# Cell positions by pairs of columns, gathers ahead of their one-hots, layer 1's one-hots on VectorE, and stores that wait a group later

## The chip, the cores and the metric

One NeuronCore of one Trainium2 chip runs one program. The metric is the device time of one execution in microseconds (us). The time before is the median of 3 executions, and a trace of one more execution is what the rows below are taken from.

## The reference

Four layers of a graph network over N = 3125 nodes of D = 256 features and E = 50000 edges, each followed by a mixture of experts; each half is added to x:

```python
x = x + L0_gnn(layernorm(x), edge_attr_64, edge_weight1, src, dst, ...)
x = x + L0_moe(layernorm(x), ...)          # 8 experts, two per node
x = x + L1_gnn(layernorm(x), edge_index, edge_attr_16, ...)
x = x + L1_moe(layernorm(x), ...)
x = x + L2_gnn(...);  x = x + L2_ffn(...)
x = x + L3_gnn(layernorm(x), edge_index, edge_attr_128, ...)
x = x + L3_moe(layernorm(x), ...)

# L0_gnn, by edge, summed over its source node
Wij = (ssp(rbf @ Wf1 + bf1) @ Wf2 + bf2) * dist_cut
m = segment_sum(h[idx_j] * Wij, idx_i, n)
# L1_gnn: attention with 4 heads of 64; x_l, x_r are two maps of x
e = leaky_relu(x_l[src] + x_r[dst] + ea @ W_e, 0.2)
logits = einsum('ehc,hc->eh', e, att)
a = exp(logits - segment_max(logits, dst)[dst])
out = segment_sum(x_l[src] * a[..., None], dst) / segment_sum(a, dst)
# L3_gnn: the same with one head of 256
```

## The kernel before

The stages follow each other: `layer_0`, `edge_means`, `l1_gnn`, `l1_ffn`, `l2_gnn`, `l2_ffn`, `l3_gnn`, `l3_ffn`. Each writes out its own work for every engine, in program order, with semaphores between the engines. A name in the trace begins with its stage (`l0n`, `l0e`, `l0fg`, `l1e`, `l3e`, ...).

**Numbering and scattering the edges (l0n).** Edges are regrouped by node, so that 128 edges of a tile fall on 128 nodes at most. `CellNumbering` works out where each edge goes: 390 columns of 128 edges, in 30 groups of 13. For a column VectorE makes a one-hot (L530), TensorE makes running counts of the cells in one half of PSUM (three matmuls, L686 to L688), and VectorE takes the edge's own count out of it (L604). A column's matmuls wait until the column two before has been taken (`taken`), and a take waits for its own column's matmuls (`run_ready`); so there is one signal each way per column, over two PSUM banks. GpSimd (POOL) meanwhile waits for a group's positions (L611), copies them and the records (L738, L740), and issues 13 indirect DMAs that scatter the records (L744).

**Edge batches (l0e, l1e, l3e).** A batch is 4 tiles of 128 edges; there are 110 batches. `Gather` loads a batch's records, makes integer indices of the far nodes (`idx`) and one-hots of the near nodes (`onehot`, 128x512), and gathers the far nodes' rows by 4 indirect DMAs on POOL (L966). The gather waits for `hot_ready` and for `rows_free`, with 5 buffers of rows. `skewed` (L1004) writes a loop in which each step of a turn works on the batch of that turn, or, with a lag, on one of some turns before: five turns are one body. In `l0e` and `l3e` VectorE makes indices and one-hots (`mark_nodes`, L923); in `l1e` POOL makes them (a cast, L991, and four compares, L993).

**Attention (gat_edges: l1e with 4 heads, l3e with 1).** A turn of VectorE in `l1e` is, in program order: the tile maxima of each head (L2810, "units"), the running maximum (L2820 to L2832), join (L3049, PSUM plus gathered rows) and bend (L3054, the leaky relu) of two pairs of tiles, then the fall of the logits below the maximum (L2837, L2840), the first pair's totals (L2853, four instructions, one for each head), the logits (L3076, sums over a head), and the second pair's totals. POOL multiplies the bent sums by the attention vector (L3071) between the bend and the sums, two batches behind its gathers. ScalarE takes exponents (L2935) and weighs the gathered rows by them (L2944, L2946), which frees them (`rows_free`). TensorE turns the logits and the one-hots round (L2888, L2873) and sums (L2899).

**Experts (l0fg, l1fg, l3fg).** `moe_groups` walks over groups of 256 rows (32, 32 and 16 of them). POOL stores a group's output (L2483), waits for it to land, and only then frees its buffer (`y_free`); there are two such buffers. In `l0fg` POOL also scatters three columns of records for each group in front of its store (the records by destination, L738 to L744).

## Time and profile before

| what | us |
|---|---|
| median of 3 executions (7917.30 to 7920.55) | 7918.61 |
| the profiled execution, its own time | 7906.11 |
| its span from the first to the last instruction | 7904.6 |
| around the span (7906.11 - 7904.6) | 1.5 |

The mean granted TensorE clock of the profiled execution is 0.809 of full speed. The profiled execution took 12.5 us less than the median. The trace gives each instruction's engine, line of the kernel, operation, tiles, start and duration, and what ended the idle time before it. Several views are used: sums over a stretch of the span by engine, groups of instructions by line, the waits by what ended them, and the instructions of one engine in order of time. A name of a releaser can be that of another tile which shared a semaphore or a buffer.

### The profile page before, as it was taken

Reading aid. Unit: us, or ns where it says so; the run is one execution under the profiler, and the core shown is the slowest. Engines: PE = TensorE matmul, PEld = TensorE weight load, DVE = VectorE, ACT = ScalarE, POOL = GpSimd, SP = SyncE. Lnnn points to the kernel's source line nnn. Section 1 sums busy time; section 2 is a strip of 40 time slices with the busy share of each in tenths; the row PEclk is TensorE's granted clock in tenths of the full one; section 3 lists DMA queues with packets and bytes.
Section 4 is the critical chain, followed back from the end, with each engine's and each line's share of the span. In section 5 each row is a group of like instructions: output and inputs, shape, how many; then the busy total and the mean of one; then the engine's idle time right before and its main releaser. Section 6 shows DMA issues by size and latency. Waiting matters only on the chain. (4 is left out here: it accounts for less than half of the span.)

```text
span 7904.6 us, 122980 instructions
## 1 busy us (share of the span) xinstructions
PE 5484.5 (69%) x25542; PEld 4082.6 (52%) x25543; DVE 4414.0 (56%) x14744; ACT 2671.7 (34%) x7622; POOL 3178.5 (40%) x3961
## 2 busy tenths in 40 slices
PE   3333488888626486777777288876998996677665
PEld 2112256555524485555555156653656774555554
DVE  6334666666411357998998488874432115555613
ACT  0000255555301242555555011112532333555411
POOL 2665255555554304777776300003310002555312
PEclk7555699999758558999998599997997997777777
DMA  8111133333336331222222355543430003444343
GB/s 327 43 42 35 55 91 92 91 93 90 85 108 177 82 69 51 58 58 57 57 57 45 53 179 176 173 161 112 133 92 13 12 8 83 109 109 113 68 138 118
DMA packets 843805, 734.18 MB, mean 93 GB/s; under 512 B 405868, under 2 KB 742310, under 8 KB 843250
## 3 DMA queue, kind: packets, MB, share of 16 engines
q1 hardware_dynamic: 634722, 375.09, 17.2%
q0 software_dynamic: 124736, 296.50, 13.3%
q10 hardware_dynamic: 84176, 60.72, 2.3%
q8 instruction: 58, 0.95, 0.0%
q14 instruction: 113, 0.93, 0.0%
HBM read 519.10 MB, written 215.01 MB: 93 GB/s over the span
## 5 line engine op out<-in xcount | busy, mean ns | idle before, releaser
L966 POOL DMA_INDIRECT l3e_rows<-table,l3e_idx x440 | 423.3, 962 | 1048.3 <-DVE l3e_onehot L923 903.1
L966 POOL DMA_INDIRECT l0e_rows<-table,l0e_idx x440 | 429.6, 976 | 467.3 <-DVE l0e_onehot L923 342.3
L2888 PE MATMUL l1e_ps_row<-net_ident,l1e_logit 128*128 128x128 f32 x1760 | 312.1, 328 | 297.0 <-DVE l1e_logit L3076 283.6
L966 POOL DMA_INDIRECT l1e_rows<-table,l1e_idx x440 | 434.0, 986 | 197.5 <-issue 93.0
L2899 PE MATMUL l3e_ps_s<-l3e_weighted,l3e_onehot 128*128 128x257 f32 x880 | 340.4, 552 | 230.0 <-ACT l3e_weighted L2946 104.6
L2944 ACT ACTIVATE l1e_weighted<-l1e_rows,l1e_power 128x64 f32<-128x64 f32 x1760 | 463.2, 334 | 14.8 <-ACT l1e_power L2935 6.8
L1213 PE MATMUL l0e_ps_w<-l0e_wf,l0e_hidT 128*128 128x256 f32 x1760 | 452.5, 415 | 1.6 <-DVE l0e_hidT L1149 1.6
L1213 PEld LDWEIGHTS l0e_ps_w<-l0e_wf,l0e_hidT 128*128 128x128 f32 x1760 | 356.4, 208 | 153.1 <-issue 99.0
L2888 PEld LDWEIGHTS l1e_ps_row<-net_ident,l1e_logit 128*128 128x128 f32 x1760 | 243.0, 166 | 369.2 <-issue 306.7
L744 POOL DMA_INDIRECT records_by_src<-l0n_rec_src,l0n_pos_at_src x390 | 375.1, 962 | 134.6 <-issue 112.9
L686 PE MATMUL l0n_cell_ps<-l0n_cell_hot,l0n_cell_before 128*128 128x175 bf16 x390 | 128.2, 329 | 393.5 <-DVE l0n_cell_posf L604 220.4
L2899 PEld LDWEIGHTS l3e_ps_s<-l3e_weighted,l3e_onehot 128*128 128x128 f32 x880 | 228.1, 275 | 311.8 <-issue 141.9
L2810 DVE CUSTOM_DVE_ANT_0 l1e_masked<-l1e_ps_row,l1e_outside 128x256 f32<-128x256 f32 x880 | 331.4, 421 | 98.6 <-PE l1e_ps_row L2888 96.6
L1203 PE MATMUL l0e_ps_h<-l0e_rbfT,l0e_wf 64*128 64x512 f32 x440 | 256.0, 708 | 147.4 <-remote 65.4
L2169 DVE SCALAR_TENSOR_TENSOR l1f_total<-l1f_total,l1f_keep_now,l1fg_ps_n 128x512 uint16<-128x512 uint16 x384 | 286.8, 747 | 105.3 <-PE l1fg_ps_n L2160 104.9
L604 DVE CUSTOM_DVE_ANT_0 l0n_cell_picked<-l0n_cell_hot,l0n_cell_ps 128x175 f32<-128x175 bf16 x390 | 128.3, 335 | 388.8 <-remote 276.2
L2010 DVE SCALAR_TENSOR_TENSOR net_x<-l2fe_ps_y,l2f_mix,net_x 128x256 f32 x200 | 96.7, 484 | 425.2 <-PE l2fe_ps_y L1937 359.6
L2483 POOL DMA_DIRECT2D outputs<-l1fg_y x32 | 23.0, 718 | 763.0 <-DVE l1fg_y L2443 763.0
L1158 DVE TENSOR_TENSOR l0e_shifted<-l0e_ps_w,l0e_bf 128x512 f32<-128x512 f32 x220 | 152.1, 691 | 311.2 <-issue 256.6
L2408 ACT ACTIVATE l1fg_hT<-l1fg_ps_h,l1fg_b_cols 128x256 f32<-128x256 f32 x256 | 107.6, 471 | 635.3 <-PE l1fg_ps_h L2355 635.3
L3071 POOL TENSOR_TENSOR l1e_e<-l1e_e,l1x_att 128x512 f32<-128x512 f32 x220 | 279.2, 1272 | 97.6 <-DVE l1e_e L3054 93.3
L1973 ACT ACTIVATE l2fe_hT<-l2fe_ps_h,l2fe_own,l2fe_own 128x320 f32<-128x320 f32 x320 | 197.6, 618 | 313.9 <-PE l2fe_ps_h L1925 313.9
(746 smaller groups left out, 15703.8 us busy)
## 6 DMA issues: line engine op xcount, KB each, us to landing
counts<-l1f_total ACTq DMA_DIRECT2D x384, 128.0 KB
l1fg_w_in<-in_L_ffn_W SPq DMA_DIRECT2D x32, 1024.0 KB
l1fg_w_out<-in_L_ffn_W SPq DMA_DIRECT2D x32, 1024.0 KB
records_by_dst<-l0n_blank_dst SPq DMA_DIRECT2D x1, 32560.0 KB
l3e_rec<-records_by_dst SPq DMA_DIRECT2D x110, 296.0 KB
l2d_counts<-counts SPq DMA_DIRECT2D x208, 128.0 KB, 3.0
l2d_counts<-counts POOLq DMA_DIRECT2D x192, 128.0 KB, 2.9
l3fg_w_in<-in_L_ffn_w SPq DMA_DIRECT2D x16, 1024.0 KB
```

The lines of the kernel that those rows point to most:

```text
L744: pool.indirect_dma_start(to.records, bass.IndirectOffsetOnAxis(self.pos_at[b][:, j:j + 1], 0), at(self.rec[b], j, to.width), None).then_i ...
L966: pool.indirect_dma_start(at(self.rows[b], k, self.width), None, self.table, bass.IndirectOffsetOnAxis(self.idx[b][:, k:k + 1], 0)).then_i ...
L1158: dve.tensor_tensor(tiled(at(shifted, k, 2 * D), D), tiled(ps_w[:, k, 0:2 * D], D), bf2[:, :].unsqueeze(1).to_broadcast([P, 2, D]), ALU.ad ...
L1203: pe.matmul(ps_h[:, c, :], wf1[:, c * P:(c + 1) * P], rbfT[b][:, :], start=True, stop=True)\
L1213: ins = pe.matmul(ps_w[:, k, m * D:(m + 1) * D], hidT[b][:, c * WIDE + (2 * k + m) * P:c * WIDE + (2 * k + m + 1) * P], at(wf2, c, D), sta ...
L1973: act.activation(hT[l][:, m * GROUP + half * PART:m * GROUP + (half + 1) * PART], ps_h[:, c % 4, 0:PART], func, bias=own[l][0][:, m:m + 1] ...
L2169: dve.scalar_tensor_tensor(self.total[slot][:, :], self.total[slot - 1][:, :], self.keep_now[b][:, u:u + 1], ps, ALU.mult, ALU.add)\
L2810: ins = dve.tensor_tensor_reduce(at(masked, side * 2 + h - h0, PAIR), at(ps_row[:, side, :], h - h0, PAIR), at(outside[b], k, PAIR), 1.0, ...
L2888: ins = pe.transpose(ps_row[:, side, lo:lo + P], logit[b][:, c:c + 1].to_broadcast([P, P]), net.ident[:, :])
L2899: ins = pe.matmul(ps_s[:, k, 0:W], at(g.onehot[b], m, P), at(weighted, m, W), start=m == 2 * k, stop=m > 2 * k)
L2944: act.activation(out[:, h, 0:each], g.rows[b][:, lo:lo + each], ACT.Copy, scale=power[b][:, m * heads + h:m * heads + h + 1])
L3071: pool.tensor_tensor(e, e, self.att[:, :].unsqueeze(1).to_broadcast([P, 2, D]), ALU.mult).then_inc(self.times_att, 1)
```

## The change

- **l0n:** TensorE and VectorE signal each other once for two columns. Columns lie in two halves of each of the two banks, so that four are held; where a group of 13 ends inside a pair, a semaphore `odd_taken` covers the copy of its positions.
- **Gather:** the old `hot` is split in `find` (indices, signal `idx_ready`) and `hot` (one-hots, signal `hot_ready`). The gather waits for `idx_ready` only. `find` stands first in VectorE's turn, and `hot` comes one turn later.
- **l0e:** VectorE's one-hots, hidden layer, messages and sums come one turn later.
- **l1e:** POOL makes no indices and one-hots; VectorE does, with `find` and `hot`. The multiplies come three batches after the gathers, and VectorE's other steps one turn later.
- **Totals with 4 heads:** per pair one product of the old totals with the shrink factors (broadcast over 65 columns), then one sum with PSUM, in place of four instructions.
- **Stores:** POOL no longer waits for a store right after it; it waits for the store of the group before, in front of the next one.

```diff
@@ CellNumbering
+    def run_ps(self, j):
+        return self.ps[:, j // 2 % 2, j % 2 * 256:j % 2 * 256 + CELLS]
...
             for c in range(self.COLUMNS):
-                side = (b * self.COLUMNS + c) % 2
-                dve.wait_ge(self.run_ready, g * self.COLUMNS + c + 1)
-                dve.tensor_tensor_reduce(self.picked[side][:, 0:CELLS], self.hot[b][:, c * KEYS:c * KEYS + CELLS],
-                                         self.ps[:, side, 0:CELLS], 1.0, 0.0, ALU.mult, ALU.add,
-                                         self.posf[b][:, c:c + 1]).then_inc(self.taken, 1)
+                j = g * self.COLUMNS + c
+                if j % 2 == 0:
+                    dve.wait_ge(self.run_ready, j // 2 + 1)
+                ins = dve.tensor_tensor_reduce(self.picked[j % 4][:, 0:CELLS], self.hot[b][:, c * KEYS:c * KEYS + CELLS],
+                                               self.run_ps(j), 1.0, 0.0, ALU.mult, ALU.add, self.posf[b][:, c:c + 1])
+                if j % 2:
+                    ins.then_inc(self.taken, 1)
+                elif c == self.COLUMNS - 1:
+                    ins.then_inc(self.odd_taken, 1)
...
-            pe.wait_ge(self.taken, j + 1)
+            if j % 2 == 0:
+                pe.wait_ge(self.taken, j // 2 + 1)
...
@@ Gather
     def gather_batch(self, pool, q, b):
-        pool.wait_ge(self.hot_ready, q + 1)
+        pool.wait_ge(self.idx_ready, q + 1)
         pool.wait_ge(self.rows_free, q + 1)
...
+    def find(self, eng, q, i, b):
         eng.wait_ge(self.rec_loaded[b], i * 16 + 16)
+        eng.tensor_copy(self.idx[b][:, :], self.column(b, self.placed.far)).then_inc(self.idx_ready, 1)
+
+    def hot(self, eng, q, i, b):
         eng.wait_ge(self.hot_free, q + 1)
...
         mark_nodes(eng, self.net, self.onehot[b], self.column(b, self.placed.near)).then_inc(self.hot_ready, 1)
...
@@ l0_gnn_edges
-            skewed(dve, (0, lambda q, i, b: g.hot(dve, q, i, b)), (2, message), (1, hide), (3, add))
+            skewed(dve, (0, lambda q, i, b: g.find(dve, q, i, b)), (1, lambda q, i, b: g.hot(dve, q, i, b)),
+                   (3, message), (2, hide), (4, add))
...
@@ moe_groups
+                if not isinstance(g, int) or g:
+                    pool.wait_ge(stored[1 - b], (i + b) * 16)
+                    pool.sem_inc(y_free, 1)
                 pool.wait_ge(y_ready, (g + 2) * TILES)
                 pool.sem_inc(pool_tick, 1)
                 pool.dma_start(to.outputs[bass.ds(g * SLICE, SLICE), :].rearrange("(t p) d -> p t d", p=P),
                                tiled(y[b][:, :], D)).then_inc(stored[b], 16)
-                pool.wait_ge(stored[b], i * 16 + 16)
-                pool.sem_inc(y_free, 1)
...
@@ gat_edges
-                    for h in range(heads):
-                        own = slice(h * (each + 1), (h + 1) * (each + 1))
-                        ins = dve.scalar_tensor_tensor(total[k][:, own], total[1 - k][:, own], shrink[b][:, k * heads + h:k * heads + h + 1],
-                                                       ps_s[:, k, own], ALU.mult, ALU.add)
-                    ins.then_inc(total_ready, 1)
-                return 4, step
...
+                    dve.tensor_tensor(by_head(total[k][:, :], each + 1), by_head(total[1 - k][:, :], each + 1),
+                                      at(shrink[b], k, heads).unsqueeze(2).to_broadcast([P, heads, each + 1]), ALU.mult)\
+                        .then_inc(total_shrunk, 1)
+                    dve.wait_ge(total_shrunk, n + 1)
+                    dve.tensor_tensor(total[k][:, :], total[k][:, :], ps_s[:, k, 0:W], ALU.add).then_inc(total_ready, 1)
+                return 5, step
...
-            early, middle, late, hot = ((2, lambda q, i, b, part=part: part(dve, q, i, b)) for part in logits.vector_steps())
-            ends = ((3, fall), add(0), late, add(1)) if UNITS > 1 else (late, (0, hot[1]), (3, fall), add(0), add(1))
-            skewed(dve, *units[:UNITS + 1], (3, raise_first), *units[UNITS + 1:], early, (3, raise_second), middle, *ends)
+            early, middle, late, find, hot = ((lag, lambda q, i, b, part=part: part(dve, q, i, b)) for lag, part in
+                                              zip((3, 3, 3, 0, 1), logits.vector_steps()))
+            ends = (hot, (4, fall), add(0), late, add(1)) if UNITS > 1 else (late, hot, (4, fall), add(0), add(1))
+            skewed(dve, find, *units[:UNITS + 1], (4, raise_first), *units[UNITS + 1:], early, (4, raise_second), middle, *ends)
...
@@ L1Logits
-        skewed(pool, (0, lambda q, i, b: self.g.hot(pool, q, i, b, self.pool_tick)), (0, lambda q, i, b: self.g.gather_batch(pool, q, b)),
-               (2, lambda q, i, b: self.multiply(pool, q)))
+        skewed(pool, (0, lambda q, i, b: self.g.gather_batch(pool, q, b)), (3, lambda q, i, b: self.multiply(pool, q)))
```

Where the order of instructions changes is seen in three pieces of the two programs. First, TensorE in `l0n`, the first four columns' running counts before (the three matmuls of a column are L686, L687 and L688; `l0n_cell_taken` is VectorE's signal):

```order
L686 MATMUL l0n_cell_ps<-l0n_cell_hot,l0n_cell_before 128x175 [waits l0n_cell_taken,l0n_cell_hot_ready,l0n_cell_upto_ready]
L687 MATMUL l0n_cell_ps<-l0n_cell_upto_high,l0n_cell_ident 128x175
L688 MATMUL l0n_cell_ps<-l0n_cell_upto_low,l0n_cell_ident 128x175
L686 MATMUL l0n_cell_ps<-l0n_cell_hot,l0n_cell_before 128x175 [waits l0n_cell_taken]
L687 MATMUL l0n_cell_ps<-l0n_cell_upto_high,l0n_cell_ident 128x175
L688 MATMUL l0n_cell_ps<-l0n_cell_upto_low,l0n_cell_ident 128x175
L686 MATMUL l0n_cell_ps<-l0n_cell_hot,l0n_cell_before 128x175 [waits l0n_cell_taken]
```

and the same place now:

```order
L698 MATMUL l0n_cell_ps<-l0n_cell_hot,l0n_cell_before 128x175 [waits l0n_cell_taken,l0n_cell_hot_ready,l0n_cell_upto_ready]
L699 MATMUL l0n_cell_ps<-l0n_cell_upto_high,l0n_cell_ident 128x175
L700 MATMUL l0n_cell_ps<-l0n_cell_upto_low,l0n_cell_ident 128x175
L698 MATMUL l0n_cell_ps<-l0n_cell_hot,l0n_cell_before 128x175
L699 MATMUL l0n_cell_ps<-l0n_cell_upto_high,l0n_cell_ident 128x175
L700 MATMUL l0n_cell_ps<-l0n_cell_upto_low,l0n_cell_ident 128x175
L698 MATMUL l0n_cell_ps<-l0n_cell_hot,l0n_cell_before 128x175 [waits l0n_cell_taken]
```

Every second column's wait is gone. Second, VectorE at the end of a steady turn of `l1e` and the start of the next, before (L3054 is the second bend, L2810 the next turn's first unit):

```order
L3054 SCALAR_TENSOR_TENSOR l1e_e<-l1e_e 128x512
L2837 TENSOR_TENSOR l1e_power<-l1e_logit,l1e_ps_top 128x16
L2840 TENSOR_SCALAR l1e_power<-l1e_power 128x16
L2853 SCALAR_TENSOR_TENSOR l1e_total<-l1e_total,l1e_shrink,l1e_ps_s 128x65 x4
L3076 TENSOR_REDUCE l1e_logit<-l1e_e 128x8 x2
L2848 REGISTER_ALU
L2853 SCALAR_TENSOR_TENSOR l1e_total<-l1e_total,l1e_shrink,l1e_ps_s 128x65 x4
L2805 ISA
L2810 ISA l1e_masked,l1e_tile_top<-l1e_ps_row,l1e_outside 128x256
```

and now (the same steps are L3075 and L2824; L937 is the one-hots, L1003 the indices, L2869 the product and L2873 the sum of the totals):

```order
L3075 SCALAR_TENSOR_TENSOR l1e_e<-l1e_e 128x512
L1006 REGISTER_ALU
L937 TENSOR_TENSOR l1e_onehot<-net_columns,l1e_rec 128x512
L2851 TENSOR_TENSOR l1e_power<-l1e_logit,l1e_ps_top 128x16
L2854 TENSOR_SCALAR l1e_power<-l1e_power 128x16
L2869 TENSOR_TENSOR l1e_total<-l1e_total,l1e_shrink 128x260
L2873 TENSOR_TENSOR l1e_total<-l1e_total,l1e_ps_s 128x260
L3097 TENSOR_REDUCE l1e_logit<-l1e_e 128x8 x2
L2869 TENSOR_TENSOR l1e_total<-l1e_total,l1e_shrink 128x260
L2873 TENSOR_TENSOR l1e_total<-l1e_total,l1e_ps_s 128x260
L1003 CAST l1e_idx<-l1e_rec 128x4
L2819 ISA
```

The turn has the one-hots and the indices more, and four instructions for the totals in place of eight. Third, POOL in a steady turn of `l1e` now (L981 is the gather, L3092 the multiply; the cast and the compares that stood ahead of the gather are gone):

```order
L981 DMA l1e_rows<-table,l1e_idx 128x256 x4
L3090 ISA
L3092 TENSOR_TENSOR l1e_e<-l1e_e,l1x_att 128x512
L3090 REGISTER_ALU
L3092 TENSOR_TENSOR l1e_e<-l1e_e,l1x_att 128x512
```

The multiplies still stand behind the gather, and belong to a batch three turns older than it.

## Rows read from the trace of the kernel before

**Rows 1.** Sums over stretches: length, busy us by engine, clock, DMA share, GB/s.

```profile
128.00:730.00 602.00, 219.09 (x1170) 113.99 (x1170) 208.00 (x1199) 0.00 (x0) 364.59 (x427) 0.50 0.22 66
...
914.00:2008.00 1094.00, 942.58 (x3524) 647.85 (x3524) 673.51 (x1325) 556.75 (x990) 649.04 (x836) 0.91 0.35 90
2319.00:2588.00 269.00, 169.70 (x640) 134.34 (x640) 46.98 (x97) 28.14 (x65) 124.80 (x188) 0.82 0.60 174
3039.00:4346.00 1307.00, 947.85 (x5280) 757.05 (x5280) 1145.59 (x3970) 746.02 (x3081) 984.35 (x1210) 0.91 0.22 56
```

**Rows 2.** Waits in l0n, 128 to 730: total us, times, longest.

```profile
DVE l0n_cell_picked L604 <- remote: 276.2, 85, 5.3
POOL l0n_rec_src L738 <- DVE l_pos_src L611: 220.5, 15, 125.0
```

**Rows 3.** L0n in order of time: start, us, engine, line, operation.

```profile
401.32 0.96 POOL L744 DMA_INDIRECT records_by_src<-l0n_rec_src,l0n_pos_at_src  x1 [0.30 <-issue]
...
401.74 0.35 PE L688 MATMUL l0n_cell_ps<-l0n_cell_upto_low,l0n_cell_ident 78*128 78x175 bf16 x1
...
406.72 0.34 DVE L604 CUSTOM_DVE_ANT_0 l0n_cell_picked<-l0n_cell_hot,l0n_cell_ps 128x175 f32<-128x175 bf16 x1 [2.35 <-remote]
```

**Rows 4.** Waits in l0fg, 2330 to 2580 us.

```profile
DVE l0fg_y L2443 <- POOLq L2486: 83.7, 25, 7.1
...
POOL l0fg_rec_dst L738 <- DMA outputs<-l0fg_y: 82.7, 29, 4.1
```

**Rows 5.** POOL in l0fg in order of time.

```profile
2446.67 0.19 POOL L738 COPY l0fg_rec_dst<-l_meta_dst 128x12 f32 x1 [2.54 <-DMA outputs<-l0fg_y]
...
2451.38 0.76 POOL L2483 DMA_DIRECT2D outputs<-l0fg_y  x1
2454.59 0.19 POOL L738 COPY l0fg_rec_dst<-l_meta_dst 128x12 f32 x1 [2.46 <-DMA outputs<-l0fg_y]
```

**Rows 6.** The profile's costliest groups: the store of layer 1's groups.

```profile
L2483 POOL DMA_DIRECT2D outputs<-l1fg_y x32 | 23.0, 718 | 763.0 <-DVE l1fg_y L2443 763.0
```

**Rows 7.** Groups by line in l1e, 3039 to 4346 us.

```profile
L2810 DVE CUSTOM_DVE_ANT_0 l1e_masked<-l1e_ps_row,l1e_outside 128x256 f32<-128x256 f32 x880 | 331.4, 421 | 98.6 <-PE l1e_ps_row L2888 96.6
...
L3054 DVE SCALAR_TENSOR_TENSOR l1e_e<-l1e_e 128x512 f32<-128x512 f32 x220 | 291.1, 1323 | 3.8
...
L993 POOL TENSOR_SCALAR l1e_onehot<-net_columns,l1e_rec 128x128 f32<-128x128 f32 x440 | 258.6, 599 | 0.0
...
L3049 DVE TENSOR_TENSOR l1e_e<-l1e_ps_x,l1e_rows 128x512 f32<-128x512 f32 x220 | 150.3, 683 | 17.9 <-DMA l1e_rows<-table,l1e_idx 17.9
```

**Rows 8.** VectorE in l1e in order of time.

```profile
3704.18 2.48 DVE L3054 SCALAR_TENSOR_TENSOR l1e_e<-l1e_e 128x512 f32<-128x512 f32 x1
3706.58 0.16 DVE L2837 TENSOR_TENSOR l1e_power<-l1e_logit,l1e_ps_top 128x16 f32<-128x16 f32 x1
...
3706.97 0.86 DVE L2853 SCALAR_TENSOR_TENSOR l1e_total<-l1e_total,l1e_shrink,l1e_ps_s 128x65 f32<-128x65 f32 x4
3707.74 1.27 DVE L3076 TENSOR_REDUCE l1e_logit<-l1e_e 128x8 f32<-128x512 f32 x2
...
3718.03 0.16 DVE L2837 TENSOR_TENSOR l1e_power<-l1e_logit,l1e_ps_top 128x16 f32<-128x16 f32 x1
```

**Rows 9.** POOL in l1e in order of time.

```profile
3704.81 1.29 POOL L3071 TENSOR_TENSOR l1e_e<-l1e_e,l1x_att 128x512 f32<-128x512 f32 x1
...
3711.39 1.03 POOL L966 DMA_INDIRECT l1e_rows<-table,l1e_idx  x1 [0.82 <-POOL l1e_onehot L993]
```

**Rows 10.** ScalarE in l1e, the last weighing of a batch.

```profile
3711.42 0.20 ACT L2946 ACTIVATE l1e_weighted<-l1e_power 128x4 f32<-128x4 f32 x1
```

**Rows 11.** Groups by line in l3e, 6660 to 7400 us.

```profile
L923 DVE TENSOR_TENSOR l3e_onehot<-net_columns,l3e_rec 128x512 f32<-128x512 f32 x99 | 68.0, 687 | 0.0
```

**Rows 12.** Waits in l3e, 6660 to 7400 us.

```profile
DVE l3e_power L2837 <- DMA l2d_counts<-counts: 139.8, 33, 7.0
```

43 lines of the change are left out of this document (25 added, 18 removed).

## The prediction

> **What bounds the kernel now.** No engine is busy all the time; each stage has its own limit, so I first read the sums over stretches, then the waits inside each stage that the change touches, then single rows in order of time. [rows 1] show four stretches. In l0n, 128 to 730 us, no engine is at its limit: VectorE is busy 208 of 602 us and POOL 365. In l0e TensorE is busy 943 of 1094 us. In l0fg nothing is: TensorE 170 of 269 us, DMA share 0.60. In l1e VectorE is busy 1146 of 1307 us and is the bound. So the questions are which signal l0n and l0fg wait for, and what VectorE's turn in l1e is made of.
>
> In l0n, [rows 2] show VectorE waiting 276.2 us in 85 waits for a column's counts, with a releaser that the trace calls remote. [rows 3] show one of them: a column's last matmul ends at 401.74 + 0.35 = 402.09, and its take starts at 406.72, 4.6 us later, while POOL issues one scatter after another (0.96 us each, 0.30 between). It is the right column: a take is followed by the matmuls of the column two further on, so the matmuls at 401.74 belong to the second take after the one at 401.07. POOL in its turn waits 220.5 us for positions, 125.0 of them once, at the start [rows 2].
>
> In l0fg, [rows 4] show POOL waiting 82.7 us in 29 waits for its own store to land, and VectorE 83.7 us for POOL to free a buffer. [rows 5] show the period: POOL's copy at 2446.67 and the next at 2454.59, 7.92 us, of which the last 2.46 are this wait.
>
> In l1e a turn, from fall to fall, takes 3718.03 - 3706.58 = 11.45 us [rows 8]. The bends (L3054) take 1323 ns on average against 683 for the joins (L3049), which have the same shape [rows 7]. The trace shows why: the second bend at 3704.18 takes 2.48 us [rows 8], and POOL's multiply runs from 3704.81 to 3706.10 [rows 9]; the bend ends after it. That costs 2 x (1.323 - 0.683) = 1.28 us a turn. The Trainium skill ("SBUF — State Buffer", section "Who interferes with whom") says that a VectorE instruction with two SBUF inputs and a GpSimd instruction that reads SBUF block each other whole. The bend reads the sums twice, and this trace agrees with the rule.
>
> **The change part by part.**
>
> *Pairs in l0n.* The signals each way go from 390 to 195; matmuls and takes stay. If lateness belongs to a signal, half of the 85 waits go, 138 us, but POOL becomes the bound first: outside its first wait it waits 220.5 - 125.0 = 95.5 us [rows 2], and this is the most that can come off. With POOL never idle, its scatters delay signals all the time, so the limit isn't reached. If lateness belongs to TensorE's work, nothing comes off. I take half the limit, -50 us, bounds -95 and 0. What comes after the last take (730 us) is VectorE's own work and moves along.
>
> *Stores.* The wait of 2.5 us for 32 groups leaves POOL's chain: 82.7 us at most [rows 4]. POOL's period would be 7.92 - 2.46 = 5.46 us. Next are TensorE (170 / 32 = 5.3 us a group) and the DMA engines (0.60 x 269 / 32 = 5.0 us) [rows 1]. Three limits so close don't overlap perfectly; I take 6.2 us a group, 32 x (7.92 - 6.2) = -55 us, bounds -20 and -83. In front of the store POOL now waits for the store of the group before, issued a whole period ago; a landing takes 2.5 us, so that wait is empty. In l1fg and l3fg the store is late by VectorE's result: POOL waits 763.0 us for it in l1fg [rows 6], so nothing changes.
>
> *Layer 1's one-hots.* POOL loses 258.6 us of compares [rows 7], which lay beside VectorE's longer chain. VectorE gets per turn a one-hot instruction, 0.69 us by the same instruction in l3e [rows 11], and the indices, 0.17 us by the nearest small instruction, the fall, 0.16 us [rows 8]: +0.86 us. Every VectorE step of a turn except `find` comes one batch later, so nothing more waits in the queue.
>
> *Totals.* Four instructions took 3707.74 - 3706.97 = 0.77 us [rows 8]. Two of 260 columns, at half the join's 683 ns for 512 columns [rows 7], take 0.35 each and one signal between: 0.7 to 0.9 us. I put it at nothing, bounds -15 and +29 us (220 x -0.07 and 220 x 0.13).
>
> *Multiplies three batches back.* The multiplies stand behind the gather on POOL. Because the fall now lags by four, the gather of a batch needs the buffer that ScalarE's weighing of the same VectorE turn frees: 3711.42 + 0.20 = 3711.62 [rows 10], 5.04 us after the fall. The gather takes 0.82 before its first DMA [rows 9], then 4 x 0.96 + 3 x 0.30 [rows 3], and ends 10.6 us after the fall; two multiplies of 1.29 [rows 9] follow, to 13.2. The next fall is at 11.45. So both bends lie ahead of the multiplies, and the 1.28 us go. The second logit sum ran 3707.74 + 0.6 - 3706.58 = 1.8 us after the fall; the second multiply ends 13.2 - 11.45 = 1.75 after it, just in time. But the one-hots and the first product stand where the multiplies run, and both read two SBUF tiles; I charge 0.2 us a turn. Sum: 0.86 - 1.28 + 0.2 = -0.22 us, by 110 turns -24 us. Bounds: nothing lost to the multiply, -46 us; the loss stays whole, +95 us.
>
> *Indices ahead of one-hots in l0e and l3e.* The gathers no longer wait for the one-hots, but still for a free buffer. In l0e TensorE sets the turn [rows 1], and rows were there before: 0, bounds -30 and +30 us. In l3e VectorE's fall waits 139.8 us in 33 waits under a borrowed name [rows 12]; these are late signals as in l0n, and POOL's four gather DMAs will fall on another part of the turn. Whether fewer or more signals are hit the trace doesn't tell: 0, bounds -140 and +60 us. Two deeper pipelines drain one short turn longer: +4 us.
>
> **The sum:** -50 - 55 - 24 + 4 = -125 us. The trace's execution would go from 7906.1 to 7781.1; it stood 12.5 us under the median, so against the median I forecast 7918.6 - 125 = 7793.6 us.
>
> **The rivals.**
>
> *A: lateness in l0n belongs to TensorE's work, not to the signal.* For it: the late take follows three full matmuls, and only a modelled end stands in the trace. The Trainium skill ("Perfetto Trace Analysis", "Per-instruction lifecycle") says that TensorE's end is worked out, not observed, and that the signal's way is not shown; no row here can tell the two apart. Against: the delay is there only while POOL issues. Then l0n gains nothing: 7793.6 + 50 = 7844 us.
>
> *B: the multiply shuts out more of VectorE's turn, and the kernel is slower.* One-hots and two products join the bends as instructions with two SBUF inputs, against the same 2 x 1.29 us of multiply. If POOL's multiplies hold VectorE for their whole length, the loss goes from 1.28 to 2.58 us, and a turn gains 0.86 + 1.30 = 2.2 us, 238 us in all. It decides from the point where the turn passes 11.45 + 101 / 110 = 12.4 us (101 is what the other terms give). A turn of 12.85 gives +154 in place of -24: 7793.6 + 178 = 7972 us. Against it: by the rows above the bends move out of the multiply's way. The Trainium skill's rule on SBUF, of which the bend's row above is an instance, speaks for this case.
>
> *C: l3e's late signals go.* If the gathers move away from the fall, 139.8 us go [rows 12]: 7654 us. For it: their wait no longer follows the one-hot just ahead of the fall. Against: four DMAs still run in every turn, with their own waits.
>
> That the gather isn't brought forward at all, since `rows_free` holds it, is part of the forecast: nothing is counted for it.
>
> **How the numbers follow.** Forecast 0.62, A 0.14, B 0.12, C 0.12. A measurement can tell about 0.2%, 16 us, from no change. Faster: 0.59 of the forecast's case, 0.12 of A's, all of C's, 0.83. Same: 0.02 each of the forecast, A and B, 0.06. Slower: 0.10 of B and 0.01 of the forecast, 0.11. The range goes from C at 7655 to a little under no change, 7915, since l0n at 0, l0fg at -20 and l1e at +20 lie together near there; it leaves out most of B and the lower half of C.
>
> **What would show it.** Right: the take phase of l0n shorter by about 50 us with POOL's waits nearly gone; l0fg's POOL period near 6.2 us, and no wait named after the outputs; bends of 0.7 us in l1e and a turn near 11.2 us, the gather's start behind ScalarE's last weighing; stages of the experts in layers 1 and 3 as before. Wrong: takes still 3 us apart under POOL's scatters (A); products, one-hots or bends over 1 us beside L3092, and a turn over 12 us (B); a wait for rows at the joins or at l3e's weighing, which I count at nothing; l3e shorter or longer by more than 30 us.

## The result and the profile after

| | before | after |
|---|---|---|
| median, us | 7917.96 (10 executions) | 8054.01 (9 executions) |
| ratio, with its 95% interval | 1 | 1.0168 (1.0155 to 1.0181) |
| profiled execution: span, us | 7904.6 | 8032.6 |
| mean granted TensorE clock | 0.809 | 0.805 |

One of the nine executions after took 21729.67 us at a granted clock of 0.65, and the ratio leaves it out. The kernel became 1.7% slower, where I had forecast 1.6% faster with 7915 us as the upper end. The two traces differ by 128 us, and the stages (from a stage's first instruction to its last) say where:

| stage | before, us | after, us | difference | I had forecast |
|---|---|---|---|---|
| l0n | 888.5 | 879.8 | -8.7 | -50 |
| l0e | 1094.5 | 1068.1 | -26.4 | 0 |
| l0u | 115.8 | 124.7 | +8.9 | (none) |
| l0fg | 269.4 | 197.4 | -72.0 | -55 |
| l1e | 1306.2 | 1561.2 | +255.0 | -24 |
| l3e | 835.6 | 813.0 | -22.6 | 0 |

Every other stage differs by about 3 us or less. Layer 1's attention alone loses twice what the rest gains. The sums over the four stretches of [rows 1], in the trace after:

```profile
128.00:717.00 589.00, 190.15 (x1170) 145.00 (x1170) 191.67 (x1197) 0.00 (x0) 363.81 (x426) 0.50 0.22 67
905.00:1973.00 1068.00, 930.53 (x3524) 642.65 (x3524) 675.01 (x1327) 556.61 (x990) 654.21 (x836) 0.92 0.37 93
2290.00:2488.00 198.00, 143.49 (x641) 115.05 (x641) 47.43 (x97) 28.10 (x65) 125.23 (x188) 0.93 0.79 237
2939.00:4500.00 1561.00, 1038.05 (x5280) 864.62 (x5280) 1312.45 (x3748) 744.42 (x3079) 728.12 (x660) 0.82 0.19 47
```

In l1e VectorE is busy for 1312 us where it was for 1146, and POOL for 728 where it was for 984; the granted clock is 0.82 there, for 0.91. In l0fg the same work of TensorE and DMA lies in 198 us, with a DMA share of 0.79. TensorE's busy time there fell from 170 to 143 us for the same matmuls, as the granted clock rose from 0.82 to 0.93. In l0n the take phase is 589 us long for 602.

**l1e.** The groups by line answer to [rows 7] (the bend is now L3075, the one-hots L937, the cut of the fallen logits at zero L2854, the totals' product L2869):

```profile
L3075 DVE SCALAR_TENSOR_TENSOR l1e_e<-l1e_e 128x512 f32<-128x512 f32 x220 | 256.7, 1167 | 3.8
...
L2854 DVE TENSOR_SCALAR l1e_power<-l1e_power 128x16 f32<-128x16 f32 x110 | 110.8, 1007 | 3.8
...
L2869 DVE TENSOR_TENSOR l1e_total<-l1e_total,l1e_shrink 128x260 f32<-128x260 f32 x220 | 102.7, 467 | 4.9 <-ACT net_work L2980 4.3
L937 DVE TENSOR_TENSOR l1e_onehot<-net_columns,l1e_rec 128x512 f32<-128x512 f32 x110 | 102.4, 931 | 0.0
```

The bends take 1167 ns on average, where they were to fall to about 700: the first bend of a turn takes 0.68 us, as it did before, and the second 1.65 (before, 1.96). The one-hots take 931 ns for the 687 they take in l3e [rows 11]. The cut, 16 columns wide, takes 1007 ns. Before, it took 216:

```profile
L2840 DVE TENSOR_SCALAR l1e_power<-l1e_power 128x16 f32<-128x16 f32 x110 | 23.7, 216 | 3.8
```

In order of time after, VectorE at the start of a pass of the loop and at the end of the same turn:

```profile
3615.94 0.17 DVE L1003 CAST l1e_idx<-l1e_rec 128x4 int32<-128x4 f32 x1 [2.67 <-issue]
...
3622.08 1.45 DVE L3075 SCALAR_TENSOR_TENSOR l1e_e<-l1e_e 128x512 f32<-128x512 f32 x1
3623.45 0.68 DVE L937 TENSOR_TENSOR l1e_onehot<-net_columns,l1e_rec 128x512 f32<-128x512 f32 x1
...
3624.24 1.03 DVE L2854 TENSOR_SCALAR l1e_power<-l1e_power 128x16 f32<-128x16 f32 x1
```

and POOL beside it:

```profile
3602.29 0.97 POOL L981 DMA_INDIRECT l1e_rows<-table,l1e_idx  x1 [5.52 <-ACTq L2968]
...
3621.69 1.28 POOL L3092 TENSOR_TENSOR l1e_e<-l1e_e,l1x_att 128x512 f32<-128x512 f32 x1
3623.70 1.54 POOL L3092 TENSOR_TENSOR l1e_e<-l1e_e,l1x_att 128x512 f32<-128x512 f32 x1 [0.74 <-DVE l1e_e L3075]
```

The second bend starts at 3622.08, but the first multiply runs until 3621.69 + 1.28 = 3622.97, and the bend ends 0.6 us after that. The cut starts at 3624.24 and ends at 3625.27, with the second multiply (3623.70 + 1.54 = 3625.24). These two multiplies stand behind a gather that had waited for the indices, after the pause in the first row; in most turns it waits for something else. The gather at 3602.29, one turn earlier, began after a wait of 5.52 us, and the table of waits says for what:

```profile
ACT l1e_power L2954 <- DVE l1e_power L2854: 498.8, 104, 5.5
...
POOL l1e_rows L981 <- ACTq L2968: 438.3, 78, 6.3
...
DVE l1e_idx L1003 <- issue: 52.7, 20, 2.9
```

POOL waits 438.3 us in 78 waits for ScalarE's sequencer, that is for the weighing to free a buffer of rows. ScalarE waits 498.8 us for the cut, 346.2 before. So there is a ring: the cut, the weighing, the gather of the next batch, the multiplies behind that gather, and the next turn's second bend and cut, which the multiplies hold up. The last row is a cost that I had no term for: VectorE stands still at the first instruction of l1e's loop, 2.6 us on average in 20 of its passes (3615.94 above is one). The page's list of DMA queues shows what comes with it, before

```profile
q14 instruction: 113, 0.93, 0.0%
```

and after:

```profile
q14 instruction: 212, 1.74, 0.1%
```

In l1e these packets of code come five at a time in each pass of the loop. Before, there were none in the steady loop.

**l0n.** A pair's last matmul and its take:

```profile
404.37 0.35 PE L700 MATMUL l0n_cell_ps<-l0n_cell_upto_low,l0n_cell_ident 78*128 78x175 bf16 x1
...
414.98 0.34 DVE L610 CUSTOM_DVE_ANT_0 l0n_cell_picked<-l0n_cell_hot,l0n_cell_ps 128x175 f32<-128x175 bf16 x1 [5.72 <-remote]
```

The counts end at 404.72 and are taken at 414.98, 10.3 us later; for a single column it was 4.6 us [rows 3]. Where a take waits over 1 us and so does the next one, they follow each other 3.49 us apart for single columns (median, before) and 6.37 for pairs (after): a late pair costs nearly as much as two late columns. The waits answer to [rows 2], a third fewer, and longer:

```profile
DVE l0n_cell_picked L610 <- remote: 302.0, 58, 8.5
```

**l0fg.** POOL's store, answering to [rows 5]:

```profile
2391.33 0.76 POOL L2496 DMA_DIRECT2D outputs<-l0fg_y  x1
...
2396.85 0.76 POOL L2496 DMA_DIRECT2D outputs<-l0fg_y  x1
2397.61 0.20 POOL L752 COPY l0fg_rec_dst<-l_meta_dst 128x12 f32 x1
```

From store to store it is 5.52 us here, which is also the median of the 31 steps, and nothing stands between the store and the next copy. The steps run from 5.46 to 7.80 us, with a mean of 6.00; before, the mean was 8.32.

### The profile page after: what moved, and what is told of

It reads as the page before. It is cut to its first block and busy times, and to the rows that moved or that the text cites. A ratio compares the mean times of both kernels' runs of the same rounds, so it can differ in the third digit from the quotient of the medians.

```text
span 8032.6 us, 122186 instructions
## 1 busy us (share of the span) xinstructions
PE 5482.2 (68%) x25542; PEld 4165.4 (52%) x25543; DVE 4567.8 (57%) x14524; ACT 2663.7 (33%) x7622; POOL 2930.7 (36%) x3411
## 3 DMA queue, kind: packets, MB, share of 16 engines
q14 instruction: 212, 1.74, 0.1%
## 5 line engine op out<-in xcount | busy, mean ns | idle before, releaser
L981 POOL DMA_INDIRECT l1e_rows<-table,l1e_idx x440 | 427.5, 972 | 1091.7 <-DVE l1e_idx L1003 539.1
L981 POOL DMA_INDIRECT l3e_rows<-table,l3e_idx x440 | 426.5, 969 | 1011.4 <-DVE l3e_idx L1003 657.6
L2907 PE MATMUL l1e_ps_row<-net_ident,l1e_logit 128*128 128x128 f32 x1760 | 377.1, 383 | 463.0 <-DVE l1e_logit L3097 420.1
L981 POOL DMA_INDIRECT l0e_rows<-table,l0e_idx x440 | 429.5, 976 | 425.3 <-DVE l0e_idx L1003 287.2
L2907 PEld LDWEIGHTS l1e_ps_row<-net_ident,l1e_logit 128*128 128x128 f32 x1760 | 312.9, 202 | 520.0 <-issue 442.5
L1223 PEld LDWEIGHTS l0e_ps_w<-l0e_wf,l0e_hidT 128*128 128x128 f32 x1760 | 354.1, 207 | 149.9 <-issue 96.6
L2918 PE MATMUL l3e_ps_s<-l3e_weighted,l3e_onehot 128*128 128x257 f32 x880 | 315.0, 517 | 162.2 <-ACT l3e_weighted L2965 95.2
L2824 DVE CUSTOM_DVE_ANT_0 l1e_masked<-l1e_ps_row,l1e_outside 128x256 f32<-128x256 f32 x880 | 336.9, 421 | 137.2 <-PE l1e_ps_row L2907 124.7
L3092 POOL TENSOR_TENSOR l1e_e<-l1e_e,l1x_att 128x512 f32<-128x512 f32 x220 | 300.6, 1373 | 98.6 <-DVE l1e_e L3075 89.8
L2918 PEld LDWEIGHTS l3e_ps_s<-l3e_weighted,l3e_onehot 128*128 128x128 f32 x880 | 210.2, 256 | 241.4 <-ACT l3e_weighted L2965 112.4
L1983 ACT ACTIVATE l2fe_hT<-l2fe_ps_h,l2fe_own,l2fe_own 128x320 f32<-128x320 f32 x320 | 197.4, 617 | 313.5 <-PE l2fe_ps_h L1935 313.5
```

What stands on the lines that cost most here:

```text
L981: pool.indirect_dma_start(at(self.rows[b], k, self.width), None, self.table, bass.IndirectOffsetOnAxis(self.idx[b][:, k:k + 1], 0)).then_i ...
L1223: ins = pe.matmul(ps_w[:, k, m * D:(m + 1) * D], hidT[b][:, c * WIDE + (2 * k + m) * P:c * WIDE + (2 * k + m + 1) * P], at(wf2, c, D), sta ...
L1983: act.activation(hT[l][:, m * GROUP + half * PART:m * GROUP + (half + 1) * PART], ps_h[:, c % 4, 0:PART], func, bias=own[l][0][:, m:m + 1] ...
L2824: ins = dve.tensor_tensor_reduce(at(masked, side * 2 + h - h0, PAIR), at(ps_row[:, side, :], h - h0, PAIR), at(outside[b], k, PAIR), 1.0, ...
L2907: ins = pe.transpose(ps_row[:, side, lo:lo + P], logit[b][:, c:c + 1].to_broadcast([P, P]), net.ident[:, :])
L2918: ins = pe.matmul(ps_s[:, k, 0:W], at(g.onehot[b], m, P), at(weighted, m, W), start=m == 2 * k, stop=m > 2 * k)
```

## The experiments

Twelve kernels ran, four to a group, each group on a chip of its own with its own executions of the kernel before (medians 7909.1 for e1 to e4, 7913.3 for e5 to e8 and 7987.5 us for e9 to e12). Only e1, e8 and e11 have several executions; of the others, which have one, the lengths of stages are compared and not the whole time. l1e took between 1555 and 1561 us wherever it stood as the change has it (the trace after, e7, e9, e12), so its length can be compared across groups. l0n, l0e and l3e were 1 to 7% longer in the third group, and are compared inside a group.

### e1: layer 1 as before, all else as changed

```diff
+    def hot_by_parts(self, eng, q, i, b, tick):
...
+        eng.tensor_copy(self.idx[b][:, :], self.column(b, self.placed.far)).then_inc(self.idx_ready, 1)
+        for k in range(BATCH):
+            ins = eng.tensor_scalar(at(self.onehot[b], k, P), self.net.columns[:, :], self.column(b, self.placed.near, k),
+                                    None, ALU.is_equal)
...
-        skewed(pool, (0, lambda q, i, b: self.g.gather_batch(pool, q, b)), (3, lambda q, i, b: self.multiply(pool, q)))
+        skewed(pool, (0, lambda q, i, b: self.g.hot_by_parts(pool, q, i, b, self.pool_tick)),
+               (0, lambda q, i, b: self.g.gather_batch(pool, q, b)), (2, lambda q, i, b: self.multiply(pool, q)))
```

(and the old lags and totals of VectorE in l1e.)

> The changed kernel with layer 1's attention stage (l1e) as before: one-hots and indices on POOL, the old lags, the multiply two batches back, four instructions for the totals; pairs in l0n, indices ahead in l0e and l3e and the later store wait stay. The changed kernel's trace is longer in l1e alone (1561 us against 1306) and shorter in l0n (by 9), l0e (26), l0fg (72) and l3e (23). If the stages do not depend on each other, l1e is back at 1306 us and the kernel at 8034 - 255 = 7779 us by the trace, about 7790 as a median, 1.6% under the kernel before. If the savings elsewhere came with layer 1's change (a rival), they go too and the kernel is near 7918 us.

Measured: 7750.28 us, 0.9794 of before (0.9776 to 0.9812). The other parts of the change do not hang on layer 1's: l0fg 200 us, l0n 875, l3e 822. That is more than I expected, since l1e is not back at 1306 but at 1255 us. One thing there differs from the kernel before: the gather waits for its indices alone. POOL in l1e:

```profile
3608.79 2.35 POOL L1011 TENSOR_SCALAR l1e_onehot<-net_columns,l1e_rec 128x128 f32<-128x128 f32 x4
3611.30 1.03 POOL L981 DMA_INDIRECT l1e_rows<-table,l1e_idx  x1 [0.17 <-issue]
...
3616.36 1.28 POOL L3102 TENSOR_TENSOR l1e_e<-l1e_e,l1x_att 128x512 f32<-128x512 f32 x1
```

The compares end at 3611.14 and the gather starts 0.17 us later, for 0.82 before [rows 9]. The second bends wait less for the multiplies behind it: 1.74 us on average, for 1.96. e11 tests this by itself.

### e2: four instructions for the totals

```diff
-                    dve.tensor_tensor(by_head(total[k][:, :], each + 1), by_head(total[1 - k][:, :], each + 1),
-                                      at(shrink[b], k, heads).unsqueeze(2).to_broadcast([P, heads, each + 1]), ALU.mult)\
-                        .then_inc(total_shrunk, 1)
-                    dve.wait_ge(total_shrunk, n + 1)
-                    dve.tensor_tensor(total[k][:, :], total[k][:, :], ps_s[:, k, 0:W], ALU.add).then_inc(total_ready, 1)
+                    for h in range(heads):
+                        own = slice(h * (each + 1), (h + 1) * (each + 1))
+                        ins = dve.scalar_tensor_tensor(...)
```

> The changed kernel with four instructions for a pair's totals, as before, and nothing else undone. Theory of the loop (the gather of l1e now waits for the weighing of the same turn, so the multiplies run against the second bend, the one-hots and the cut at zero, and the cut holds back the weighing): l1e stays at 1561 us, within 40. Theory of the totals (the two broadcast instructions with two SBUF inputs are what the multiply shuts out): l1e falls by over 100 us.

Measured: 8034.08 us, l1e 1527.5, which is 27 to 34 us less than in the four traces with the totals as changed. The totals are not the main cause. Nor does the run price them, since it also moves the loop's code: the pauses at the loop's start are shorter, 28.4 us in 21 waits for the 52.7 in 20.

### e3: layer 1's indices in the same turn as its one-hots

```diff
-                                              zip((3, 3, 3, 0, 1), logits.vector_steps()))
+                                              zip((3, 3, 3, 1 if UNITS > 1 else 0, 1), logits.vector_steps()))
...
-        skewed(pool, (0, lambda q, i, b: self.g.gather_batch(pool, q, b)), (3, lambda q, i, b: self.multiply(pool, q)))
+        skewed(pool, (0, lambda q, i, b: self.g.gather_batch(pool, q, b)), (2, lambda q, i, b: self.multiply(pool, q)))
```

> The changed kernel with layer 1's indices one batch later, in the same turn as its one-hots, and the multiply two batches behind the gather, so that the multiply stands at the same place of VectorE's turn and the gather needs a buffer that was freed a turn earlier. VectorE's instructions are the same in number and order. Theory of the loop: no gather waits for ScalarE's weighing any more and l1e falls from 1561 to 1400 us or less. Theory of the load (VectorE simply has more to do): l1e stays within 40 us of 1561.

Measured: 7932.75 us, l1e 1452.7, which is 108 less with the same instructions. No wait of the gather for ScalarE is left. It is short of the 1400 that I expected, since the multiplies still meet the second bend and the cut, if not the one-hots. By line in l1e:

```profile
L3075 DVE SCALAR_TENSOR_TENSOR l1e_e<-l1e_e 128x512 f32<-128x512 f32 x220 | 245.0, 1114 | 3.8
...
L2854 DVE TENSOR_SCALAR l1e_power<-l1e_power 128x16 f32<-128x16 f32 x110 | 117.8, 1071 | 3.8
...
L937 DVE TENSOR_TENSOR l1e_onehot<-net_columns,l1e_rec 128x512 f32<-128x512 f32 x110 | 74.7, 679 | 0.0
```

So the ring through the weighing is real and costs about 1 us a turn; the collisions that are left cost more, 94 us on the bends and 99 on the cut against their lengths without any multiply (e4).

### e4: no multiply

```diff
-            pool.tensor_tensor(e, e, self.att[:, :].unsqueeze(1).to_broadcast([P, 2, D]), ALU.mult).then_inc(self.times_att, 1)
+            pool.sem_inc(self.times_att, 1)
```

> The changed kernel without POOL's multiply by the attention vector in l1e (left out, so the logits are sums without weights); POOL only signals. Theory of the loop: bends, one-hots, and cut at zero run at 0.69, 0.69 and 0.17 us, a turn falls from 13.96 us by 1.0 (second bend) + 0.8 (cut) + 0.2 (one-hots) + what the loop added, to 11.5 or less, l1e to 1290 us or less. Theory of the load: only the 1.28 us a turn that the kernel before lost on its bends too, l1e near 1561 - 141 = 1420 us.

Measured: 7815.62 us, l1e 1328.6. Bends, one-hots and cut are at their own lengths:

```profile
L3075 DVE SCALAR_TENSOR_TENSOR l1e_e<-l1e_e 128x512 f32<-128x512 f32 x220 | 151.5, 689 | 3.9
...
L937 DVE TENSOR_TENSOR l1e_onehot<-net_columns,l1e_rec 128x512 f32<-128x512 f32 x110 | 77.0, 700 | 0.0
...
L2854 DVE TENSOR_SCALAR l1e_power<-l1e_power 128x16 f32<-128x16 f32 x110 | 19.2, 175 | 3.8
```

So POOL's multiply is worth 1561 - 1329 = 233 us of l1e, nearer to the theory of the loop (1290) than to that of the load (1420). VectorE's rows account for it: against this run, the changed kernel loses 105 us on the bends, 92 on the cut, 25 on the one-hots and 9 on the product of the totals, 231 us or 2.1 us a turn. In the kernel before, bends and cut lost 144 us by the same measure, 1.3 us a turn.

But the run also shows what I had taken for paid: with no multiply at all, l1e is still 22 us longer than before, when the multiply was in it. Two more of its rows say why:

```profile
L1003 DVE CAST l1e_idx<-l1e_rec 128x4 int32<-128x4 f32 x110 | 18.2, 166 | 63.1 <-issue 52.5 <-DMA l1e_rec<-records_by_dst 10.6
...
DVE l1e_power L2851 <- DMA records_by_dst<-l0fg_rec_dst,l0fg_pos_at_dst: 59.8, 71, 1.2
```

The one-hots (77.0 us), the indices (18.2) and the pauses for code (52.5) eat up what the bends and the cut give back, and VectorE waits 59.8 us at the fall, under a borrowed name, where it waited some 6 before. Other waits got shorter (2.7 us at the joins for 17.9, none at the logit sums for 21.2), which leaves the 22 us.

### e5: a memset in the multiply's place

```diff
-            pool.tensor_tensor(e, e, self.att[:, :].unsqueeze(1).to_broadcast([P, 2, D]), ALU.mult).then_inc(self.times_att, 1)
+            pool.memset(self.e[k][:, :], 0.0).then_inc(self.times_att, 1)
```

> The changed kernel with POOL's multiply in l1e replaced by a memset of the same sums (all logits become zero): an instruction that writes SBUF and reads none. If it is the shared reading of SBUF that shuts VectorE out, as the Trainium skill (SBUF - State Buffer, Who interferes with whom) says of instructions with two SBUF inputs, the bends and one-hots stay at 0.7 us beside it; the cut at zero (a tensor_scalar, one input) is the open one. l1e is then near the run without the multiply, 1329 us plus at most 30. If any POOL instruction on SBUF shuts VectorE out, bends beside it last longer and l1e lies by the memset's own length above 1329 us.

Measured: 7833.70 us, l1e 1344.2:

```profile
L3075 DVE SCALAR_TENSOR_TENSOR l1e_e<-l1e_e 128x512 f32<-128x512 f32 x220 | 151.6, 689 | 3.9
...
L3092 POOL MEMSET l1e_e<- 128x512 f32 x220 | 112.2, 538 | 55.5 <-DVE l1e_e L3075 50.0 <-issue 5.2
...
L937 DVE TENSOR_TENSOR l1e_onehot<-net_columns,l1e_rec 128x512 f32<-128x512 f32 x110 | 75.9, 690 | 0.0
...
L2854 DVE TENSOR_SCALAR l1e_power<-l1e_power 128x16 f32<-128x16 f32 x110 | 54.1, 492 | 3.8
```

l1e is within the 30 us above e4 that I allowed. The bends (689) and the one-hots (690) don't notice an instruction that only writes SBUF: in 38 of 110 turns a memset ran beside the one-hots for over 0.1 us, and these took 0.68 us, the others 0.69. For the bends there are only 15 such meetings among 220. The cut does notice it: 492 ns on average, for 175 without any POOL instruction; 0.89 us in the 49 turns where a memset ran beside it, 0.17 in the others. The Trainium skill ("SBUF — State Buffer", "Who interferes with whom") agrees on both: instructions with two SBUF inputs meet only POOL instructions that read, and a `tensor_scalar` belongs to the operations that it names as able to use both ports and then to block. I had drawn the first half of that section into the prediction and not the second.

### e6: the loop's code elsewhere

```diff
+            for n in range(64 if UNITS > 1 else 0):
+                dve.memset(pad[:, n:n + 1], 0.0)
             dve.memset(top[:, :], -HUGE).then_inc(cleared, 1)
```

> The changed kernel with 64 one-column memsets on VectorE ahead of l1e's loop, which move the loop's instructions to other addresses and cost some 5 us. In the changed kernel the instruction queue fetches five packets in each pass of l1e's loop, and VectorE stands still for 2.7 us at the loop's start (20 times, 52.7 us); the kernel before, whose body has as many instructions, does neither. If the cause is where the loop lies, the packets (212 in all before) fall by about 100 and l1e gets some 50 us shorter. If the cause is the loop's length or something else in it, nothing changes but the 5 us.

Measured: 8028.74 us, l1e 1535.1. The packets are back to the number of before,

```profile
q14 instruction: 113, 0.93, 0.0%
```

and the pauses at the loop's start are gone. The loop has 290 instructions of VectorE in a pass in the changed kernel, here too, and 295 before, so it is where it lies that decides, not how long it is. Of 52.7 us of pauses only 26 came off l1e. The waits for TensorE's rows rose by 15 us and those at the fall by 13, from 124.7 and 4.7:

```profile
DVE l1e_masked L2827 <- PE l1e_ps_row L2910: 139.7, 196, 1.3
...
DVE l1e_power L2854 <- DMA records_by_dst<-l0fg_rec_dst,l0fg_pos_at_dst: 17.8, 22, 1.0
```

The granted clock in l1e is 0.79, for 0.82. Whether the clock makes these waits longer no run shows by itself.

### e7 and e9: why a pair is late

```diff
+            spare = self.ps[:, j // 2 % 2, j % 2 * 256 + 176:j % 2 * 256 + 240]
+            pe.matmul(spare, self.before[:, :], self.hot[g % 2][:, c * KEYS:c * KEYS + 64], start=True, stop=True)
             pe.matmul(out, self.before[:, :], self.hot[g % 2][:, c * KEYS:c * KEYS + CELLS], start=True, stop=False)
```

> The changed kernel with a fourth matmul of 64 columns for each column of edges in l0n, into a spare part of PSUM that nobody reads. Signals stay as they are. Pairs did not shorten l0n much (880 us against 888): a pair's signal is 8 to 14 us late where a column's was 4 to 7. If lateness grows with TensorE's instructions while POOL scatters (my rival A), the late phases get a third longer and l0n gains 60 us or more. If it belongs to the signal, l0n changes by less than 15 us.

Measured: 8094.28 us; l0n 904.0, against 877 to 879 in the three other runs of its group. The waits for counts are fewer and longer than in the changed kernel (12.8 us the longest, where 8.5 was):

```profile
DVE l0n_cell_picked L610 <- remote: 330.7, 54, 12.8
```

The 25 to 27 us lie between the two expectations. About 10 of them are the added matmuls' own time: TensorE is busy for 200.8 us over the take phase, for 190.2 in the changed kernel. e9 leaves TensorE's work alone and adds signals:

```diff
-            pe.matmul(out, self.before[:, :], self.hot[g % 2][:, c * KEYS:c * KEYS + CELLS], start=True, stop=False)
-            pe.matmul(out, own, at(self.upto_high, i, CELLS), start=False, stop=False)
+            pe.matmul(out, self.before[:, :], self.hot[g % 2][:, c * KEYS:c * KEYS + CELLS], start=True, stop=False).then_inc(self.more_signals, 1)
+            pe.matmul(out, own, at(self.upto_high, i, CELLS), start=False, stop=False).then_inc(self.more_signals, 1)
```

> The changed kernel with two more signals for each column in l0n: the first and the second matmul also raise a semaphore that nobody waits for, so TensorE sends five signals for a pair where it sent one, with the same matmuls. With the fourth matmul l0n went from 880 to 904 us. If lateness belongs to signals, l0n gains clearly more than those 24 us; if it grows with TensorE's instructions alone, l0n stays at 880 us within 10.

Measured: 8137.09 us, l0n 888.0, against 888.3 in e10, whose l0n is the changed kernel's, in the same group. Its waits:

```profile
DVE l0n_cell_picked L611 <- remote: 315.0, 56, 10.0
```

Five signals for one change nothing, as I expected if lateness grows with TensorE's instructions alone; one small matmul more does, and by more than its own time. So lateness goes with TensorE's instructions and not with signals. That it needs POOL's scatters is read from where the late takes lie in the traces; no run takes the scatters away, and what slows TensorE's results no run here shows.

### e10: no cut

```diff
-                dve.tensor_tensor(power[b][:, :], logit[b][:, :], ps_top, ALU.subtract).then_inc(power_step, 1)
-                dve.wait_ge(power_step, 2 * q + 1)
-                dve.tensor_scalar(power[b][:, :], power[b][:, :], 0.0, None, ALU.min).then_inc(power_step, 1)
+                dve.tensor_tensor(power[b][:, :], logit[b][:, :], ps_top, ALU.subtract).then_inc(power_step, 2)
```

> The changed kernel without the cut of the fallen logits at zero in l1e and l3e (L2854, which guards against rounding alone); the exponent waits for the fall. In the changed kernel this instruction takes 1.01 us for 0.17, since the multiply shuts it out, and ScalarE's weighing waits for it 498.8 us in all. Theory of the loop (the cut holds back the weighing, that the gather, that the next multiplies): a turn falls by more than the 0.83 us, l1e from 1561 to 1460 us or less. If the multiply then only shuts out the product of the totals behind it instead, on VectorE alone, l1e falls by less than 50 us.

The instruction is left out in l3e too, which has the same line. Measured: 8107.10 us, l1e 1494.1, 64 less than the 1558 and 1559 of e9 and e12 in the same group. That is between the two expectations. The collision moves on to the next instruction, as the rival had it:

```profile
L3072 DVE SCALAR_TENSOR_TENSOR l1e_e<-l1e_e 128x512 f32<-128x512 f32 x220 | 240.6, 1093 | 3.8
...
L2866 DVE TENSOR_TENSOR l1e_total<-l1e_total,l1e_shrink 128x260 f32<-128x260 f32 x215 | 177.3, 825 | 0.0
...
L937 DVE TENSOR_TENSOR l1e_onehot<-net_columns,l1e_rec 128x512 f32<-128x512 f32 x110 | 112.6, 1024 | 0.0
```

The product (825 ns, 467 with the cut in place) and the one-hots (1024, 931 before) now meet the multiplies. Taking one instruction out of the way gives the multiply another one.

### e11: in the kernel before, the gather waits for its indices alone

```diff
-        pool.wait_ge(self.hot_ready, q + 1)
+        pool.wait_ge(self.idx_ready if self.near_on_pool else self.hot_ready, q + 1)
...
-            eng.tensor_copy(self.idx[b][:, :], self.column(b, self.placed.far))
+            eng.tensor_copy(self.idx[b][:, :], self.column(b, self.placed.far)).then_inc(self.idx_ready, 1)
```

> The kernel before with one edit: in l1e POOL's gather waits for its own indices and not for its own one-hots. With layer 1 as before, l1e was 1255 us against 1306, and this wait is the one thing that differs there: the 0.82 us between the compares and the first gather DMA shrink to 0.2. If that is the cause (POOL's work 0.6 us earlier against the second bend), l1e falls to 1255 us here too and the kernel by some 50 us, 0.6%. If l1e was shorter for another reason, it stays at 1306.

Measured: 7935.48 us, 0.9929 of before (0.9906 to 0.9952), and l1e at 1254.8, as in e1:

```profile
3610.51 2.35 POOL L995 TENSOR_SCALAR l1e_onehot<-net_columns,l1e_rec 128x128 f32<-128x128 f32 x4
3613.03 1.03 POOL L968 DMA_INDIRECT l1e_rows<-table,l1e_idx  x1 [0.17 <-issue]
```

POOL's gather, 0.65 us earlier behind its compares, gives 51 us. That settles e1's surprise: this one wait is worth half a microsecond a turn, without any instruction moved to another engine. The second bends are shorter here as in e1 (1.74 us for 1.96), which is 25 of the 51 us; the path of the rest is not separated.

### e8: the multiply in halves, on top of e1

```diff
-            pool.tensor_tensor(e, e, self.att[:, :].unsqueeze(1).to_broadcast([P, 2, D]), ALU.mult).then_inc(self.times_att, 1)
+            for m in range(2):
+                e = at(self.e[k], m, D)
+                ins = pool.tensor_tensor(e, e, self.att[:, :], ALU.mult)
+            ins.then_inc(self.times_att, 1)
```

> The kernel with layer 1 as before and all other parts of the change, and POOL's multiply in two halves of 256 columns. There the second bend waits out the first multiply (a step of 1.68 us for 0.60). If the wait is the length of the POOL instruction that runs, the bend comes after a half, some 0.5 us earlier, and l1e falls from 1255 us by up to 50. Against it: POOL has only some 0.8 us of a turn free, and four instructions cost more than two; if POOL is the bound, l1e stays or grows by up to 30 us.

Measured: 7741.80 us, 0.9788 of before (0.9772 to 0.9804), l1e 1246.8. The gain on e1 is 8 us in l1e and none that the intervals can tell. The bends do fall, to 773 ns on average from 1211 in e1, but VectorE then waits 49.2 us for the multiplies at its logit sums (12.6 in e1), and the cut takes 404 ns for 174. e1 and e8 are both about 2% faster than the kernel before, and faster than the changed kernel by more.

### e12: single columns in l0n

The edit puts the class `CellNumbering` of the kernel before into the changed one.

> The changed kernel with l0n's signals for single columns as before. If pairs save what the traces show, l0n goes from 880 back to 888 us; if the pairs do more (faster takes behind each burst of scatters, hidden by something else), it goes beyond 900.

Measured: 8183.09 us, l0n 899.9, against 888.0 and 888.3 in its group, where all of l0n is 8 us longer than the 880 I started from. Pairs bring 12 us, and hide nothing more.

## Why the prediction was wrong

**The sign came from one term, layer 1's one-hots and multiplies: -24 forecast, +255 measured.** The step that failed is "So both bends lie ahead of the multiplies, and the 1.28 us go", with 0.2 us a turn charged for what stands behind the bends. Measured (e4), the multiply takes 2.1 us of a turn: 0.96 from the bends, 0.83 from the cut, 0.23 from the one-hots, 0.08 from the product.

The gather's chain was right up to one term. In the trace after (medians over 70 turns), the weighing ends 5.90 us after the fall, where I had 5.04; the gather's first DMA follows 0.82 us later, as I had it; the multiplies start at 11.56, where I had 10.6. The difference is the cut, which I had left out: it stands right behind the fall, on the only path to the weighing. Without any multiply (e4), the second bend starts at 9.12 us, the one-hots end at 10.4, and POOL is through with the gather at 10.7. So unhindered they would pass each other as I wrote. But two multiplies from 10.7 reach to 13.3, past the next fall at 11.6 and into the cut. Of what stands there I looked at the second logit sum, the one-hots and the first product. What they hold up there comes back through weighing and gather to the next multiply, and VectorE's next second bend starts at 11.10 and is still running when the first multiply starts at 11.56. Why VectorE falls back further than POOL does is not separated. e3 shows the path (108 us when the gather no longer follows the weighing), e4 the whole of the multiply (233 us), e10 the cut with what took its place (64 us).

**My rival B was what happened.** I took 154 us as its likely size and 238 as its bound. What it describes, the load and the multiply's larger loss, comes to 95 + (231 - 144) = 182 us, inside that. The 52.7 us of pauses for code, for which I had no term and of which e6 got 26 back, carry it to 235. The remaining 20 us are not separated: VectorE's waits for TensorE's rows rose by 28 us (124.7 for the 96.6 of [rows 7]) as the granted clock fell to 0.82 from 0.91, and no run varies the clock alone. I gave B a chance of 0.12, because by my own reckoning the bends had moved out of the way. The Trainium skill's rule spoke for B, and I held a reckoning without the cut against it.

**The load was right.** I added 0.86 us a turn, 95 us, for one-hots and indices. Unhindered (e4) they take 77.0 + 18.2 = 95.2 us.

**The totals:** forecast at nothing with +29 as the upper bound. In e4 product and sum take 424 and 425 ns, 187 us in all, as much as the four instructions before (187.6). What the change costs beyond that e2 can't tell, since its pauses for code are 24 us shorter too.

**l0n: -50 forecast, -9 to -12 measured.** The step that failed is that "lateness belongs to a signal". Rival A had it: a pair is late twice as long (10.3 us against 4.6), signals alone cost nothing (e9), and a matmul more in each column costs 25 us, 10 of them its own time (e7).

**l0fg: -55 forecast, -72 measured.** The mechanism was right, and the period after, 6.00 us on average, is near the 6.2 I allowed for three limits so close: POOL's own chain of 5.46 us [rows 5] is its floor, and 14 of the 31 steps stand more than 0.3 us above it. The size missed mainly by the period before: I read one, 7.92 us, where the mean of the 31 is 8.32, which is 13 of the 17 us. TensorE's limit had also moved, to 143 / 32 = 4.5 us a group from 5.3, with the granted clock: 0.91 to 0.93 in every trace with the later wait, 0.82 and 0.83 in the two without it (before, e11).

**l0e and l3e: 0 forecast.** l3e was 3 to 24 us shorter than the 835.6 us before in all runs of the first two groups that have this part, so rival C had the right direction and at most a sixth of its size. In the third group l3e is 826 to 847 us with that part and 869.9 without it (e11). l0e came out between 1068 and 1101 us against 1094.5, and longer than e11's 1126 in the third group (1137 to 1158); whether the change does anything there stays open.

**Layers 1 and 3's experts:** unchanged, as forecast (768.9 for 768.0 us, 234.8 for 235.9).

## What to carry to other kernels

Before work is moved to an engine because it has the time, draw one turn with the start and end of every instruction on both engines, and check each pair that can shut the other out, small instructions too: the cut of 16 columns, on the path to the next wait, lost 0.83 us a turn here, the one-hots of 512 columns 0.23. When a step is brought a batch ahead with the same number of buffers, ask whose release it will wait for; a wait that moves from an old turn into the present one closes a ring. And look first for the wait that isn't needed: letting a gather wait for its indices alone gave 0.7% (e11), and not waiting for one's own store 72 us (l0fg), with no work moved.
